# Four fused adapter layers on one core: the hand-over from the table stage to the first pair of token tiles is put in another order

**Profile.** How to read it: one execution, slowest core, us unless ns; L and a number is a source line. 1 busy time by engine, 2 the same in 40 slices (tenths; PEclk the granted TensorE clock), 3 DMA queues, 4 the chain that set the end, 5 groups by cost and what they waited for, 6 DMA issues and landing times.

```text
span 871.1 us, 15477 instructions
## 1 busy us (share of the span) xinstructions
PE 859.5 (99%) x4620; PEld 795.8 (91%) x4620; DVE 678.9 (78%) x1900; ACT 384.7 (44%) x859; POOL 249.0 (29%) x343
## 2 busy tenths in 40 slices
PE   9999999999999999999999999999999999999998
PEld 7788888888888889899999999999999999999997
DVE  5994545665474736699999999999999889999896
ACT  5663324444355723444534534534534435445343
POOL 2411000000001123532523524524415415325230
PEclk9999999999999999999999999999999999999999
DMA  8534697659688766556656656656656666566664
GB/s 317 193 97 133 166 252 195 186 191 336 218 270 241 159 167 158 166 165 176 201 176 181 193 175 195 200 170 190 207 153 190 186 180 191 168 187 193 176 188 147
DMA packets 120393, 166.24 MB, mean 191 GB/s; under 512 B 33142, under 2 KB 79990, under 8 KB 120310
## 3 DMA queue, kind: packets, MB, share of 16 engines
q1 hardware_dynamic: 120310, 165.26, 63.9%
HBM read 128.78 MB, written 42.73 MB: 197 GB/s over the span
## 4 chain that ended last, share of the span: by engine, by line
PE 86%; DVE 3%; DMA 3%; SPq 3%; POOL 2%; issue 1%; ACT 1%; DVEq 0%; POOLq 0%; ACTq 0%
PE ps_w L2155 14%; PE ps_d L2147 13%; PE ps_d L2155 11%; PE ps_o L2054 11%; PE ps_d L2076 10%; PE ps_o L2076 9%; PE ps_o L2168 5%; PE ps_d L2162 4%; PE ps_s L2054 3%; PE ps_o L2192 3%; PE ps_s L2198 1%; DMA mdraw<-t 1%; DMA CT_raw<-mov 1%; PE ps_w L2162 1%; DMA t<-md_main 1%
## 5 line engine op out<-in xcount | busy, mean ns | idle before, releaser
L1500 DVE TENSOR_TENSOR stat_lo<-stat_raw,stat_hi 128x512 fp32r<-128x512 f32 (+1 forms) x150 | 148.1, 1006 | 49.4 <-ACT stat_hi L1040 40.3
L1040 ACT ACTIVATE stat_hi<-stat_raw 128x512 fp32r<-128x512 f32 (+1 forms) x150 | 115.3, 789 | 67.0 <-DVE stat_raw L1518 39.8
L888 POOL TENSOR_TENSOR stat_raw<-stat_raw,ident 128x128 f32<-128x128 f32 x36 | 27.3, 761 | 256.8 <-DMA stat_raw<-stat 256.8
L933 POOL TENSOR_TENSOR w_lo<-mdraw,w_hi 128x512 fp32r<-128x512 f32 x32 | 41.4, 1295 | 162.7 <-ACT w_hi L1040 162.7
L2147 PE MATMUL ps_d<-w_hi,stat_hi 128*128 128x392 f32 x240 | 81.5, 340 | 0.7 <-issue 0.7
L2147 PE MATMUL ps_d<-w_hi,stat_lo 128*128 128x392 f32 x240 | 81.4, 339 | 0.0
L2147 PE MATMUL ps_d<-w_lo,stat_hi 128*128 128x392 f32 x240 | 81.3, 339 | 0.0
L2054 PE MATMUL ps_o<-chunk_hi,stat_hi 128*128 128x512 f32 x168 | 65.8, 392 | 1.1 <-DVE stat_lo L1500 1.1
L2054 PE MATMUL ps_o<-chunk_hi,stat_lo 128*128 128x512 f32 x168 | 65.4, 389 | 0.0
L2054 PE MATMUL ps_o<-chunk_lo,stat_hi 128*128 128x512 f32 x168 | 65.4, 389 | 0.0
L1040 ACT ACTIVATE rows_hi<-rows_raw 128x512 fp32r<-128x512 f32 x50 | 31.3, 627 | 56.2 <-DMA rows_raw<-u 28.1
(11 more groups left out here) (303 smaller groups left out, 2551.6 us busy)
## 6 DMA issues: line engine op xcount, KB each, us to landing
up<-tu SPq DMA_DIRECT2D x124, 256.0 KB, 4.2
stat_raw<-x SPq DMA_DIRECT2D x33, 512.0 KB, 3.4
mdraw<-t SPq DMA_DIRECT2D x124, 136.0 KB, 2.5
out<-outb SPq DMA_DIRECT2D x30, 512.0 KB, 4.3
stat_raw<-stat SPq DMA_DIRECT2D x52, 256.0 KB, 3.3
stat_raw<-stat SPq DMA_DIRECT2D x26, 512.0 KB, 4.9
rows_raw<-x SPq DMA_DIRECT2D x30, 256.0 KB, 3.3
chunk_raw<-mov SPq DMA_DIRECT2D x24, 256.0 KB, 5.9
```

The source lines that it names most:

```text
L888: return nc.gpsimd.tensor_tensor(out=own, in0=own, in1=ident[:, :], op=ALU.add)
L933: nc.gpsimd.tensor_tensor(out=lower_w, in0=rows, in1=upper_w.bitcast(F32), op=ALU.subtract).then_inc(pool_md, 1)
L1040: return nc.scalar.activation(dst, src, ACT.Copy)
L1500: return nc.vector.tensor_tensor(out=dst, in0=src, in1=rounded.bitcast(F32), op=ALU.subtract)
```

**Old kernel.**

| | before |
|---|---|
| time, median of 3 runs | 871.37 us (870.71 to 872.91) |
| the profiled execution | 872.91 us, span 871.1 us |
| TensorE busy | 859.5 us (99%) |
| VectorE busy | 678.9 us (78%) |
| ScalarE busy | 384.7 us (44%) |
| GpSimd busy | 249.0 us (29%) |
| granted TensorE clock | 1.00 |

**Reference program.**

```python
x = x + L0(x)      # x (64, 64, 1024) f32: dense 1024x1024, plus top-2 of 8 gated rank-16 experts
x = x + L1(x)      # per batch row: 64x64 mixing matrix weights[condition], over the channel axis
x = x + L2(x)      # rank-16 adapter chosen by id out of 64:  (x @ B[id].T) @ A[id].T
x = x + L3(x)      # dense 1024x1024 + bias, plus 2 * (x @ A[id]) @ B[id], id out of 32

# L0
base   = einsum('btd,od->bto', x, W)
logits = einsum('btd,ed->bte', x, Wr) + one_hot(language_id) * 5.0
gates  = softmax(top_2(logits)) scattered over 8 experts
out    = base + 2.0 * einsum('bter,bte,eor->bto', einsum('btd,erd->bter', x, A), gates, B)
```

**Modification.** The order of work is changed on all engines around the first pair; no matmul, load or store of data is added except that tile 1's rows are fetched in two parts (main columns and B0 columns), and tile 0's B0 columns go to `mdraw` instead of a buffer of their own. Ids are read in other places: `choose(0)` and `choose(1)` in the last groups, `choose(3)` and `choose(2)` inside `first`. In the first stage the stores of a unit come ahead of a load, and one rounding step moves from group 4 to group 3.

```diff
-    M3_AT_GROUP = {... 3: M3_STEPS[4:5], 4: M3_STEPS[5:7], 5: M3_STEPS[7:9],
+    M3_AT_GROUP = {... 3: M3_STEPS[4:6], 4: M3_STEPS[6:7], 5: M3_STEPS[7:9],
-    CHOSEN_AT = [G - 7, G - 6, G - 5, G - 4]
@@ SyncE, first stage: one unit
-                if u2:
-                    store_u2(u, C22)
-                if u + 2 < UNITS:
-                    load_a(u + 2, A11_AT)
                 ... store_md(2, ..), store_own(n), store_mb(2) ...
+                if u2:
+                    store_u2(u, C22)
+                if u + 2 < UNITS:
+                    load_a(u + 2, A11_AT)
@@ SyncE, last groups
                 if g == G - 2:
                     load_x1(0)
-                if g in CHOSEN_AT:
                     sp.wait_ge(ld_ids, 16 * 4)
-                    choose(CHOSEN_AT.index(g))
+                    choose(0)
+                    choose(1)
@@ SyncE, hand-over
-            load_md_first(0, slice(0, MAIN_COLS.stop), mdraw[:, :, 0:MAIN_COLS.stop], ld_md)
+            load_md_first(0, slice(0, MAIN_COLS.stop), ld_md)
             store_mb(1)
             sp.wait_ge(st_mb, 16 * len(D_CHUNKS))
+            load_md_first(0, B0_COLS, ld_mb)
             sp.wait_ge(pool_md, 1)
             sp.wait_ge(pool_ud, 2)
-            load_md_first(1, slice(0, FULL), mdraw, ld_md)
-            load_md_first(0, B0_COLS, b0_first, ld_mb)
+            load_md_first(1, slice(0, MAIN_COLS.stop), ld_md)
+            sp.wait_ge(pool_const, CONSTS)
+            load_mix(0, 0)
+            sp.dma_start(bias_row[:, :], bias3[None, :].to_broadcast([P, D])).then_inc(ld_once, 16)
+            sp.wait_ge(pool_mb, 2)
+            load_md_first(1, B0_COLS, ld_mb)
 
             def first():
                 load_x0(1)
-                sp.wait_ge(pool_const, CONSTS)
-                load_mix(0, 0)
-                sp.dma_start(bias_row[:, :], bias3[None, :].to_broadcast([P, D])).then_inc(ld_once, 16)
+                choose(3)
                 load_s2(1)
+                choose(2)
+                load_md(2)
                 load_s3(1)
-                load_md(2)
                 load_x1(1)
@@ GpSimd, first
                 place_w(0)
                 ud_lo(0)
+                place_b(0)
                 place_w(1)
-                place_b(0)
                 ud_lo(1)
-                mix_identity(0)
                 place_b(1)
                 place_w(2)
                 ud_lo(2)
                 place_b(2)
+                mix_identity(0)
@@ ScalarE, first
                 md_hi(1)
+                plain_hi(0)
                 ud_hi(1)
+                La_hi(0)
+                after_P7(0)
                 hgT_hi(1)
                 x0_hi(1)
-                plain_hi(0)
-                after_P7(0)
-                La_hi(0)
                 plain_hi(1)
-                mix_hi(0)
                 Rb_hi(0)
                 md_hi(2)
+                ud_hi(2)
                 Lb_hi(0)
-                ud_hi(2)
+                mix_hi(0)
@@ VectorE, first
-                hgT_lo(1)
-                x0_lo(1)
                 La_raw(0)
                 plain_lo(0)
+                La_lo(0)
+                hgT_lo(1)
+                Rb_part(0)
+                x0_lo(1)
+                Rb_raw(0)
                 hidden_sum(1)
-                Rb_part(0)
-                La_lo(0)
-                Rb_raw(0)
                 plain_lo(1)
                 hidden_total(1)
+                hidden_rows(0)
+                Rb_lo(0)
                 mix_lo(0)
-                Rb_lo(0)
-                hidden_rows(0)
@@ TensorE, first
                 hidden_product(a)
+                pe.wait_ge(pool_mb, 2 * a + 2)
+                pe.wait_ge(dve_b0, 2)
+                experts(a, plain_bank(a)[:, HL:WCOLS], YP).then_inc(pe_xp, 1)
+                experts(a, ps_x[:, 0:SH], YL).then_inc(pe_La, 1)
                 ... winograd T3, gated_rows(b), others(b) ...
-                pe.wait_ge(pool_mb, 2 * a + 2)
-                pe.wait_ge(dve_b0, 2)
-                experts(a, plain_bank(a)[:, HL:WCOLS], YP).then_inc(pe_xp, 1)
-                experts(a, ps_x[:, 0:SH], YL).then_inc(pe_La, 1)
                 pe.wait_ge(dve_hgT, b + 1)
-                hidden_product(b)
                 ... experts(b) YP, YR ...
+                hidden_product(b)
```

More of the change, by code:

```diff
@@ L130, in build @@
                 (LATE, 1), (LATE, 2), (LATE, 3)]
-    M3_AT_GROUP = {0: M3_STEPS[0:2], 1: M3_STEPS[2:3], 2: M3_STEPS[3:4], 3: M3_STEPS[4:5], 4: M3_STEPS[5:7], 5: M3_STEPS[7:9],
+    M3_AT_GROUP = {0: M3_STEPS[0:2], 1: M3_STEPS[2:3], 2: M3_STEPS[3:4], 3: M3_STEPS[4:6], 4: M3_STEPS[6:7], 5: M3_STEPS[7:9],
                    6: M3_STEPS[9:10]}
@@ L330, in build @@
         md_b0[1] = md_b0[2] = sb("md_b0_1", B0_STAGE)
-        b0_first = md_b0[1][:, 0:2 * BT, :]
         wpart5 = placed(0, "wpart5", [P, HALF], F32)
@@ L634, in load_md, with load_md_first @@
                     sp.dma_start(mdraw[:, BT + b, :], t3[chosen3[t][b]]).then_inc(ld_md, 16)
-            def load_md_first(t, columns, dst, arrived):
+            def load_md_first(t, columns, arrived):
                 for b in range(BT):
-                    sp.dma_start(dst[:, b, :], t2[chosen2[t][b]][:, columns]).then_inc(arrived, 16)
+                    sp.dma_start(mdraw[:, b, columns], t2[chosen2[t][b]][:, columns]).then_inc(arrived, 16)
                 for b in range(BT):
-                    sp.dma_start(dst[:, BT + b, :], t3[chosen3[t][b]][:, columns]).then_inc(arrived, 16)
+                    sp.dma_start(mdraw[:, BT + b, columns], t3[chosen3[t][b]][:, columns]).then_inc(arrived, 16)
             def load_mix(t, turn):
@@ L935, in place_b @@
             def place_b(t):
+                if t < BT:
+                    pool.wait_ge(ld_mb, 16 * 2 * BT * (t + 1))
                 if at(t, 0):
-                    pool.wait_ge(ld_mb, 16 * 2 * BT)
                     pool.wait_ge(st_md[1], 16 * STORES)
-                    rows = b0_first
                 else:
                     pool.wait_ge(pe_xp, t)
-                    rows = mdraw[:, :, B0_COLS]
+                rows = mdraw[:, :, B0_COLS]
                 upper_b, lower_b = [v[:, 0:MD].rearrange("p (q r) -> p q r", r=RANK) for v in b03]
```

**After the run.** Run time went up by 0.65%.

| | before | after |
|---|---|---|
| time, median | 871.04 us (869.79 to 872.91, 4 runs) | 876.68 us (876.19 to 877.86, 4 runs) |
| ratio to before | 1 | 1.0065, 95% interval 1.0044 to 1.0086 |
| the profiled execution | 872.91 us, span 871.1 us | 875.24 us, span 873.5 us |
| TensorE busy | 859.5 us | 859.3 us |

The changed kernel is 5.6 us slower. TensorE's busy time is the same, so the time came from waits.

The account below looks back on a forecast made before the run. TensorE was taken to bound the kernel, busy for 859.5 of 871.1 us, with only its hand-over waits able to move. The sum was 871.4 + 2.6 (later tile 2 rows) + 0.2 (last stores) = 874.2 us, range 870.6 to 876.4.

Parts of the forecast that it names:

- The id reads delay the rows of tile 2: Hand-over, SyncE queue: tile 2's adapter rows issued at about 347.9 instead of 345.26 us, so TensorE starts about 2.6 us later.
- The rest of the reordering (stores, one rounding step) falls where TensorE has no wait to lose.: Stores and one rounding step, outside the hand-over's counted waits: claimed to meet no TensorE wait; no time added for them.
- The waits for w_lo and b_lo of tiles 0 and 1 shrink by 0.6 us: Hand-over: TensorE's 0.4 us wait for tile 1's w_lo and part of 0.3 us for b_lo may go, together about 0.6.
- The wait of 0.9 us for h2T stays: Hand-over: GpSimd's sums stand behind w_lo and feed h2T, so TensorE's 0.9 us wait was to stay.
- The 0.2 us: Two choose calls (reads of ids into registers) right ahead of the last stores: perhaps 0.2 us on top.
- The other side: Hand-over: rows land sooner, register loads hide behind waits, gaps at w_lo, b_lo and issue shrink: about 869.8 us; chance of faster 0.13.

**Why the direction was right and the size was not.**

The time rose by 5.6 us (ratio 1.0065, 1.0044 to 1.0086), from 871.04 to 876.68 us, where 874.2 with a range up to 876.4 was forecast. The main cause is the reading of adapter ids inside the queue that loads the rows: with only those reads moved into the hand-over, the old kernel took 873.93 us instead of 870.64, +3.3 us. The second is the table stores put ahead of a load in the first stage: alone, 873.32 us instead of 871.01, +2.3 us.

- **The id reads delay the rows of tile 2, which end last.** The mechanism was right. Eight ids, priced at 5.2 us, took 4.8 (344.94 to 347.28 and 347.71 to about 350.2 us). With the first stage as before, taking the reads out of the reordered hand-over gave back 2.3 to 2.6 us (874.59 against 871.89 us, ratios 1.0041 and 1.0011). In the changed kernel as a whole it gave back 1.8 us, 874.86 instead of 876.68. The time at which it all happens was wrong: the rows were to go out at 347.9 us, and TensorE was to start on them at 355.2; they went out at 350.48, and it started at 356.84. Two errors offset this in part, by luck: the way from the first load to w_lo took 6.3 us where 7.3 were reckoned with, and TensorE, held up before by b_lo, waited 1.4 us there and not 4.0.
- **"The rest of the reordering (stores, one rounding step) falls where TensorE has no wait to lose."** This step put the stores at nothing. It failed, and it is the larger miss: in the kernel before, the new store order alone cost 2.3 us (873.32 us against 871.01, 1.5 to 3.0 by the interval). That TensorE does not wait in a stretch says nothing of the slack of the engines that feed it. In the changed kernel's trace, the load of a weight block came behind table stores in the queue, ScalarE stood 4.29 us for it before a rounding, and the read of a product bank behind that rounding came 2.5 us later than before; TensorE waited 0.7 us for it at 143 us. With the store order alone ScalarE stood 3.53 us, and that trace shows no wait of TensorE.
- **The waits for w_lo and b_lo of tiles 0 and 1 shrink by 0.6 us.** This failed. The queue was taken to be done with tile 1's main columns at 336.3 us, as before, though the four B0 loads of tile 0 now stand ahead of them. These had to wait for the store of the B0 table, which landed 4.97 us after its issue, at 334.36 us, about when GpSimd was done with tile 0 (334.82). So they did not fit into the wait, and cost about 2.0 us: tile 1's first load went out at 337.05 us instead of 334.38 (the other 0.7 us had been lost before this place), and the queue was done with the main columns at 338.9. The waits for b_lo rose from 0.3 to 2.8 us and the w_lo wait stayed at 0.4. With the first stage as before and the ids read early, this rest of the reordering took 871.89 us against 870.64, +1.25 us (0.2 to 1.7 by the interval), where a gain had been put down. Loading tile 1's B0 rows sooner, with the ids still read late, did not help (877.58 us): the time moved to the wait for tile 2's rows.
- **The wait of 0.9 us for h2T stays.** It did not. In its place TensorE waited 0.8 us for y_lo, as GpSimd made tile 0's mixing matrix at 358.71 us, behind the rows of tile 2, instead of at 343.05. With the ids read early that wait was 1.2 us. The 0.2 us put down for two sets of id reads ahead of the last stores were not measured apart.
- **A wait costs its own length.** This was taken for granted and does not hold. In the changed kernel with only its first stage put back, TensorE was busy for 2.91 of 5 us ahead of tile 2's products, with one wait of 2.1 us, and from 355.2 to 358.3 us its granted clock was 0.50, which by estimate is 1.5 us of work lost. The same showed in the old kernel with only the ids read late (a wait of 2.8 us, then 0.50 from 356.7 to 360.1 us). It was no accident of one execution: the eleven executions of these two kernels show a mean clock of 0.997 or 0.998, the 33 of the kernel before beside them 0.999 or 1.000. The Trainium skill's page "TensorE: Matmul & The Clock Gate", section "What's actually happening", says that the gate passes half or all of the pulses by how busy the engine has been recently; the traces agree. The profiled execution of the changed kernel escaped this, with shorter waits spread over the stretch (clock 0.999 over the span), while three of its four other runs show 0.996 to 0.998. The fourth and slowest, 877.86 us, shows 1.000, so the clock is not all that sets the timed runs apart from the profiled one; what else does stays open.
- **The other side**, that the register reads hide behind waits and the gaps shrink to 869.8 us, failed with the same numbers: the queue had stood idle for 2.1 us before the rows of tile 2 (343.15 to 345.26), and got 4.8 us of reads and four more loads.

The two parts, measured apart, add up to 5.9 us: 2.3 of the stores alone, and 3.6 of the changed kernel with its first stage put back (874.59 us against 871.01). The interval of the measured 5.6 us goes from 3.8 to 7.5. How the 2.3 us of the stores come about stays open: the trace with the stores alone shows no wait of TensorE for them. The rounding step, which was not run alone, stays open too, within a us or so.

**What to carry to other kernels.**

Count the instructions of an issuing queue between two loads like those of any engine: reads of ids into registers belong where the queue waits for something far away, not on the way to a load that an engine is about to need. Before a store is put ahead of a load, ask which engine works in order behind that load; that the bottleneck engine does not wait there now says nothing of how near such a wait is. And weigh a gap of some us on TensorE together with the clock behind it.

**What the runs showed of the hardware.**

One id read into registers by the SyncE queue took about 0.6 us (eight in 4.8 us, changed kernel), a little more than one load of a table row took of the same queue (0.52 us from one issue to the next, 334.52 to 335.04 us). The store of one B0 table of 256 KB took 4.97 us to land; a load of a mixing matrix of 16 KB took 1.92 us in the kernel before. TensorE's granted clock fell to 0.50 behind one wait of 2.1 us (355.2 to 358.3 us, the changed kernel with its first stage put back) and behind waits of 2.8 us in two more traces (356.7 to 360.1 us, the old kernel with only the ids read late; 359.3 to 362.7 us, the changed kernel with tile 1's B0 rows loaded first). In the hand-over of the changed kernel, whose longest wait was 1.9 us, it stayed at 1.00.
